# A GNN layer on one core: GpSimd's gathers of a pair of edge tiles wait for TensorE's product of two pairs back instead of VectorE's z of six pairs back

## The chip, the core and the metric

One core of a Trainium2 chip runs the whole kernel. The metric is device time in microseconds (us). Differences of about 0.5% (2.7 us here) can just be told from no change.

## What is computed

A pre-normalised graph layer over 1250 nodes of 512 features and 20000 edges, sorted by their target node. Cut to what matters here:

```python
h = relu(layernorm(x))                         # 1250 x 512
msg = relu(h[src] + edge_attr @ W_edge + b_edge)   # 20000 x 512
aggr = segment_sum(msg, dst)
h2 = (1 + eps) * h + aggr
# then two dense layers with layer norm and gelu, a feed-forward block, residuals
```

## The kernel before

The kernel has a start (normalise the nodes, write the table of `h + b_edge` to memory, plan the node windows), an **edge stage** and a dense stage. The change touches the edge stage alone, which runs from about 27 us to 284 us of the span.

The edges are cut into 157 tiles of 128. Four tiles are a group (40 groups), two tiles are a **pair** (79 pairs). Pair q is half `p = q % 2` of group `gr = q // 2`. For each pair:

- GpSimd issues two indirect DMAs (the **gathers**, L620), one per tile; each fetches 128 rows of 2 KB (256 KB) of the table into `rows`. `rows` has `RING = 3` groups, so six pairs: pair q writes where pair q-6 stood.
- TensorE makes the edge attributes' **product** (`embed`, L1399) into one of three PSUM places, `ps_u[0]`, `ps_u[1]`, `ps_t[1]` in turn, so that rows of a product name `ps_u`, `ps_u`, `ps_t` for three pairs running. Its last matmul raises `emb_done[p]` (L1418). Before it, TensorE waits for VectorE's z of three pairs back (L1406), which frees the place.
- VectorE adds product and rows: **z** (`add_rows`, L1071). It waits for `rows_in`, for `emb_done[p] >= gr + 1` and for its own low half of three pairs back, and raises `z_done`.
- ScalarE takes the positive part as `msg_hi` (L846), VectorE what is left as `msg_lo` (L1177), and TensorE sums both into the nodes' window through a one-hot matrix (L1431).

ScalarE's `msg_hi` of the first pair of group g waits for z of that pair and for TensorE's product of the second pair of the same group (`wait_scattered`, `emb_done[1] >= g + 1`), since that product stands behind an older sum in TensorE's order.

The program of each engine is written out in order, and each engine works in that order. TensorE's order in a step is: sum of an older second pair, product (g+1, 1), product (g+2, 0), sum of an older first pair. VectorE's is z, an older `msg_lo`, z, an older `msg_lo`. GpSimd has nothing but gathers in this stage (L616 to L622), two per pair, and one wait ahead of each pair. The first group's rows come straight from `x` (L579); pairs 2 to 78 go through the loop.

SyncE loads the attributes, 512 KB for each four pairs, and the first weights; these transfers share the DMA engines with the gathers.

Of the kernel before, what the change touches and what calls it, by code (L numbers as in the profile page):

```python
# [11 lines left out]
RING = 3  # L12
# [76 lines left out]
def fixed(gr):  # L89
    return Group(gr, gr % ATTRS, gr // RING, gr // ATTRS)  # L90


def build(nc, A, out):
# [10 lines left out]
    with ctx:  # L104
# [3 lines left out]
        def sem(name):  # L108
            return ctx.enter_context(nc.semaphore(name))
# [167 lines left out]
        emb_done = [sem("emb_done0"), sem("emb_done1")]  # L277
        z_done, msg_hi_done, msg_lo_done = (sem(n) for n in ("z_done", "msg_hi_done", "msg_lo_done"))
# [37 lines left out]
        def plan_words(engine, gr, c, n=1):  # L316

            _, words = nc.values_load_multi_w_load_instructions(
                plan[0:1, ds(gr, 1), c:c + n].rearrange("p a c -> p (a c)"), engines=[engine], min_val=0, max_val=(1 << 24) - 1,
                skip_runtime_bounds_check_because="the plan is built of fields of fixed widths")  # L320
            return words
# [244 lines left out]
        def _(pool):  # L566
# [48 lines left out]
            pool.wait_ge(table_saved, 16 * (XC + 1))  # L615
            for e in range(DIRECT, TILES):  # L616
                group, pair_now = fixed(e // TPG), e % TPG // 2
                if e % 2 == 0 and e // 2 >= 2 * RING:
                    pool.wait_ge(z_done, e // 2 - 2 * RING + 1)
                g.indirect_dma_start(rows[:, group.r, e % TPG, :], None, gather_table[:, :],  # L620
                                     bass.IndirectOffsetOnAxis(src_idx[:, e:e + 1].bitcast(u32), 0)
                                     ).then_inc(rows_in[group.slot(pair_now)], 16)  # L622
# [67 lines left out]
        def _(act):  # L690
# [117 lines left out]
            def open_next(gr):  # L808

                hi, _, number = spans_of(gr)  # L810
                prefill(hi, number)
# [881 lines left out]
```

## Time and profile before

| | us |
|---|---|
| median of 3 runs | 537.75 |
| lowest and highest run | 535.06, 537.98 |
| the profiled execution | 532.09 |
| its span, first to last instruction | 528.9 |
| mean granted clock of TensorE | 0.968 |

The profile names TensorE's matmuls PE and its weight loads PEld; DVE is VectorE, ACT is ScalarE, POOL is GpSimd. Over the span PE is busy 90%, DVE 74%, ACT 59%, POOL 52%. The ends of PE's rows are modelled by the profiler; starts are recorded. A gather's row on POOL is the issue of the transfer, not the transfer. In brackets at a row's end stands the idle time of the engine ahead of it and what is thought to have ended it; "remote" is a semaphore that the view ascribes to none of the engines' rows, "issue" is that nothing is seen to be waited for.

### The profile page before, as it was taken

How to read it: one execution, taken by the hardware profiler on the slowest of the kernel's cores; microseconds unless marked ns; L12 is line 12 of the kernel's file. 1: busy time of each engine (PE TensorE's matmuls, PEld its weight loads, DVE VectorE, ACT ScalarE, POOL GpSimd, SP SyncE). 2: the span in 40 equal slices, each digit the busy share in tenths (PEclk: the TensorE clock that was granted, in tenths of full speed). 3: DMA queues.
4: the chain of work that ended last, by engine and by line, in shares of the span. 5: the costliest groups of instructions: out<-in, count | busy, mean ns of one | idle time of the engine just before them, and what ended most of it. 6: DMA issues, size and time to landing. Idle time of an engine off the chain costs nothing.

```text
span 528.9 us, 7365 instructions
## 1 busy us (share of the span) xinstructions
PE 476.7 (90%) x1927; PEld 344.6 (65%) x1928; DVE 392.4 (74%) x561; ACT 310.4 (59%) x594; POOL 273.2 (52%) x297
## 2 busy tenths in 40 slices
PE   6659889889979889798888999999999999999994
PEld 2225455546546555465556888888888889888884
DVE  6994878977967859685986577777999866662565
ACT  5855657877766768795793555555666656013000
POOL 5577667776767656576500345533554453330252
PEclk9959799999989989999999999999999999999998
DMA  8977787768667667676603733143551231130122
GB/s 283 354 225 235 235 289 236 245 192 261 209 185 241 184 183 220 183 234 180 174 2 129 273 97 120 81 160 99 159 159 42 61 99 61 40 120 0 41 80 79
DMA packets 31430, 85.27 MB, mean 161 GB/s; under 512 B 4609, under 2 KB 4945, under 8 KB 31378
## 3 DMA queue, kind: packets, MB, share of 16 engines
q0 software_dynamic: 12560, 41.17, 26.0%
q1 hardware_dynamic: 18576, 43.34, 24.7%
q8 instruction: 21, 0.34, 0.3%
q14 instruction: 31, 0.25, 0.1%
q10 hardware_dynamic: 242, 0.17, 0.1%
HBM read 72.08 MB, written 5.24 MB: 146 GB/s over the span
## 4 chain that ended last, share of the span: by engine, by line
PE 75%; DVE 11%; issue 5%; ACT 3%; another core or an unknown queue 2%; DMA 2%; ACTq 1%; POOL 1%; DVEq 0%; POOLq 0%
PE ps_u L1397 12%; PE ps_u L1395 12%; PE ps_t L1431 12%; PE ps_u L1396 12%; PE ps_u L1413 9%; DVE z L1071 5%; PE ps_t L1397 4%; PE ps_t L1413 4%; PE ps_t L1395 4%; PE ps_t L1396 4%; DVE msg_lo L1177 3%; PE ps_t L1549 2%; DMA rows<-in_x,src_idx 1%; ACT xin L708 1%
## 5 line engine op out<-in xcount | busy, mean ns | idle before, releaser
L620 POOL DMA_INDIRECT rows<-gather_table,src_idx x153 | 162.5, 1062 | 73.0 <-issue 47.9
L846 ACT ACTIVATE msg_hi<-z 128x1024 fp32r<-128x1024 f32 (+1 forms) x79 | 82.3, 1042 | 38.5 <-remote 20.9
L1177 DVE SCALAR_TENSOR_TENSOR msg_lo<-z,msg_hi 128x1024 fp32r<-128x1024 f32 (+1 forms) x79 | 95.4, 1209 | 3.9 <-ACT msg_hi L846 2.4
L1413 PE MATMUL ps_u<-we_raw,attr_raw 128*128 128x512 f32 x134 | 73.6, 658 | 25.3 <-DVE z L1071 17.8
L638 POOL TENSOR_TENSOR var_eps<-mv,eps_t 128x1 f32<-128x1 f32 x40 | 20.0, 500 | 144.1 <-ACT squares L918 86.2
L1071 DVE TENSOR_TENSOR z<-ps_u,rows 128x1024 f32<-128x1024 f32 (+1 forms) x53 | 64.3, 1213 | 35.2 <-remote 14.6
L1431 PE MATMUL ps_t<-msg_lo,onehot 128*128 128x512 f32 x149 | 60.8, 408 | 5.7 <-issue 3.7
L1395 PE MATMUL ps_u<-w_hi,lhs_lo 128*128 128x512 f32 x160 | 64.4, 403 | 1.6 <-DVE lhs_lo L1239 1.6
L1397 PE MATMUL ps_u<-w_hi,lhs_hi 128*128 128x512 f32 x160 | 62.7, 392 | 0.0
L1396 PE MATMUL ps_u<-w_lo,lhs_hi 128*128 128x512 f32 x160 | 62.3, 389 | 0.0
L1413 PEld LDWEIGHTS ps_u<-we_raw,attr_raw 128*128 128x128 f32 x134 | 26.5, 207 | 52.2 <-issue 41.8
L1431 PE MATMUL ps_t<-msg_hi,onehot 128*128 128x512 f32 x149 | 60.3, 405 | 0.0
L769 ACT ACTIVATE apart<-iota,neg_rel_last 128x128 f32<-128x128 f32 x157 | 49.7, 387 | 0.0
L647 POOL TENSOR_TENSOR w_lo<-w_raw,w_hi 128x512 f32 (+1 forms) x24 | 32.3, 1346 | 18.8 <-ACT w_hi L908 14.1
L1071 DVE TENSOR_TENSOR z<-ps_t,rows 128x1024 f32<-128x1024 f32 x26 | 31.8, 1222 | 10.8 <-PE ps_u L1397 8.3
L1431 PEld LDWEIGHTS ps_t<-msg_lo,onehot 128*128 128x128 f32 x149 | 29.3, 197 | 14.4 <-issue 7.9
L918 ACT ACTIVATE squares<-work,neg_shift 128x512 f32<-128x512 f32 (+1 forms) x30 | 25.9, 863 | 21.6 <-DVE neg_mean L1264 21.5
L1413 PE MATMUL ps_t<-we_raw,attr_raw 128*128 128x512 f32 x66 | 33.9, 613 | 2.5 <-DVE z L1071 2.4
L1269 DVE SCALAR_TENSOR_TENSOR work<-ps_u,b 128x1024 f32<-128x1024 f32 (+1 forms) x20 | 19.1, 957 | 22.5 <-PE ps_u L1397 22.1
L1395 PEld LDWEIGHTS ps_u<-w_hi,lhs_lo 128*128 128x128 f32 x160 | 30.1, 188 | 7.7 <-DVE lhs_lo L1239 1.8
L1397 PEld LDWEIGHTS ps_u<-w_hi,lhs_hi 128*128 128x128 f32 x160 | 30.0, 188 | 6.6
L1395 PE MATMUL ps_u<-ff_in_hi,w_lo 128*128 128x512 f32 (+2 forms) x96 | 34.1, 355 | 0.0
(191 smaller groups left out, 1003.7 us busy)
## 6 DMA issues: line engine op xcount, KB each, us to landing
attr_raw<-in_attr_t SPq DMA_DIRECT2D x20, 512.0 KB
w_raw<-in_W SPq DMA_DIRECT2D x24, 256.0 KB, 2.7
tile_in<-mid SPq DMA_DIRECT2D x10, 512.0 KB, 3.5
res<-in_x SPq DMA_DIRECT2D x20, 256.0 KB, 2.7
xin<-in_x SPq DMA_DIRECT2D x5, 512.0 KB, 5.6
out<-work SPq DMA_DIRECT2D x10, 256.0 KB, 2.0
rows<-gather_table,src_idx POOLq DMA_INDIRECT x153
gather_table<-tab SPq DMA_DIRECT2D x4, 512.0 KB, 4.7
```

The source lines that it names most:

```text
L620: g.indirect_dma_start(rows[:, group.r, e % TPG, :], None, gather_table[:, :], bass.IndirectOffsetOnAxis(src_idx[:, e:e + 1].bitcast(u32), ...
L647: g.tensor_tensor(w_lo[1 - s % 2][:, cols], w_raw[:, p, :], w_hi[1 - s % 2][:, cols].bitcast(f32), ALU.subtract).then_inc(w_lo_done, 1)
L769: last = a.activation(apart[:, e, :], iota[:, 0:P], ACT.Square, bias=neg_rel_last[:, ds(g.gr, 1), e:e + 1].rearrange("p a e -> p (a e)"))
L846: a.activation(pair(msg_hi, g, p), summed(g, p), ACT.Relu).then_inc(msg_hi_done, 1)
L918: a.activation(squares[:, first:first + width], x, ACT.Square, bias=neg_shift[:, slot:slot + 1], scale=float(width) ** -0.5, accum_out=mv[ ...
L1071: v.tensor_tensor(summed(g, p), embedded(g, p), rows[:, g.r, 2 * p:2 * p + g.in_pair(p), :].rearrange("p a d -> p (a d)"), ALU.add).then_i ...
L1177: v.scalar_tensor_tensor(pair(msg_lo, g, p), summed(g, p), 0.0, pair(msg_hi, g, p).bitcast(f32), ALU.max, ALU.subtract).then_inc(msg_lo_do ...
L1395: t.matmul(o, lhs[1][cols], rhs[0][rcols], start=first, stop=False)
L1396: t.matmul(o, lhs[0][cols], rhs[1][rcols], start=False, stop=False)
L1397: return t.matmul(o, lhs[0][cols], rhs[0][rcols], start=False, stop=last)
L1413: last = t.matmul(o[:, e * D:(e + 1) * D], attr_raw[:, g.k, (2 * p + e) * P:(2 * p + e + 1) * P], we_raw[:, :], start=alone_in_bank, stop= ...
L1431: last = t.matmul(summed_in(bank), selection[:, e, :], m[:, g.r, e * D:(e + 1) * D], start=False, stop=(e == end and m is msg_hi), skip_gr ...
```

## The change

Only the wait ahead of the gathers of a pair is another one. Before, from pair 6 on, GpSimd waited for z of pair q-6, the last reader of the place in `rows`. Now it waits, from pair 2 on, until `emb_done[pair_now]` has reached `group.gr`: that is TensorE's product of the same half of the group before, pair q-2. That product itself could not begin before z of pair q-5, so the place in `rows` is free by then. No instruction of any engine moves; GpSimd alone has other waits, on pairs 2 to 5 new ones.

```diff
             for e in range(DIRECT, TILES):
                 group, pair_now = fixed(e // TPG), e % TPG // 2
-                if e % 2 == 0 and e // 2 >= 2 * RING:
-                    pool.wait_ge(z_done, e // 2 - 2 * RING + 1)
+                if e % 2 == 0:
+                    pool.wait_ge(emb_done[pair_now], group.gr)
                 g.indirect_dma_start(rows[:, group.r, e % TPG, :], None, gather_table[:, :],
```

## Rows read from the trace of the kernel before

**Rows 1.** Windows: stretch, length, busy us (and count) of PE, PEld, DVE, ACT, POOL, clock, DMA.

```profile
76.00:274.00 198.00, 175.73 (x589) 110.83 (x590) 157.91 (x144) 149.94 (x302) 127.12 (x119) 0.98 0.67 199
262.00:274.00 12.00, 11.84 (x45) 8.15 (x44) 10.50 (x10) 9.39 (x20) 0.07 (x1) 1.00 0.13 41
```

**Rows 2.** VectorE's z, 40 to 274 us: idle before it, us and times.

```profile
  remote: 15.2, 6
  PE ps_u L1397: 13.3, 5
  PE ps_t L1397: 4.3, 1
  PE ps_t L1413: 3.8, 1
```

**Rows 3.** Waits of TensorE's products: us in total, times, longest.

```profile
PE ps_u L1413 <- DVE z L1071: 11.5, 8, 2.4
PE ps_t L1413 <- DVE z L1071: 2.4, 1, 2.4
...
PE ps_u L1413 <- issue: 2.4, 1, 2.4
```

**Rows 4.** Timeline, 66 to 79 us, all engines: start, length, instruction.

```profile
69.48 1.23 DVE L1071 TENSOR_TENSOR z<-ps_u,rows 128x1024 f32<-128x1024 f32 x1
69.81 0.40 PE L1397 MATMUL ps_u<-we_hi,attr_hi 128*128 128x512 f32 x1
70.04 1.02 PE L1413 MATMUL ps_t<-we_raw,attr_raw 128*128 128x512 f32 x2
72.99 0.95 POOL L620 DMA_INDIRECT rows<-gather_table,src_idx  x1 [0.30 <-issue]
73.45 1.88 PE L1413 MATMUL ps_u<-we_raw,attr_raw 128*128 128x512 f32 x4
75.32 1.23 DVE L1071 TENSOR_TENSOR z<-ps_u,rows 128x1024 f32<-128x1024 f32 x1 [2.98 <-remote]
75.32 1.06 ACT L846 ACTIVATE msg_hi<-z 128x1024 fp32r<-128x1024 f32 x1 [5.08 <-remote]
76.69 1.10 PE L1413 MATMUL ps_u<-we_raw,attr_raw 128*128 128x512 f32 x2 [1.36 <-DVE z L1071]
76.81 1.68 POOL L620 DMA_INDIRECT rows<-gather_table,src_idx  x1 [2.87 <-DVE z L1071]
77.81 1.23 DVE L1071 TENSOR_TENSOR z<-ps_t,rows 128x1024 f32<-128x1024 f32 x1
```

**Rows 5.** Timeline of GpSimd, 57 to 74 us: first gathers after a stop.

```profile
58.28 1.68 POOL L620 DMA_INDIRECT rows<-gather_table,src_idx  x1 [0.71 <-DVE z L1071]
60.27 0.94 POOL L620 DMA_INDIRECT rows<-gather_table,src_idx  x1 [0.30 <-issue]
61.51 0.95 POOL L620 DMA_INDIRECT rows<-gather_table,src_idx  x1 [0.30 <-issue]
```

**Rows 6.** Timeline, 167 to 175 us, all engines.

```profile
167.06 0.40 PE L1397 MATMUL ps_u<-we_hi,attr_hi 128*128 128x512 f32 x1
...
169.97 0.95 POOL L620 DMA_INDIRECT rows<-gather_table,src_idx  x1 [0.30 <-issue]
...
173.16 1.22 DVE L1071 TENSOR_TENSOR z<-ps_u,rows 128x1024 f32<-128x1024 f32 x1 [3.85 <-PE ps_t L1413]
```

**Rows 7.** Timeline, 28 to 56 us, all engines: the first pairs.

```profile
29.69 3.75 PE L1413 MATMUL ps_u<-we_raw,attr_raw 128*128 128x512 f32 x4 [6.34 <-DVE z L1071]
...
34.34 1.28 POOL L620 DMA_INDIRECT rows<-gather_table,src_idx  x1 [0.30 <-issue]
...
37.18 1.49 POOL L620 DMA_INDIRECT rows<-gather_table,src_idx  x1 [0.30 <-issue]
...
41.53 0.39 PE L1397 MATMUL ps_u<-we_hi,attr_hi 128*128 128x512 f32 x1
...
44.65 0.39 PE L1397 MATMUL ps_u<-we_hi,attr_hi 128*128 128x512 f32 x1
...
53.15 1.22 DVE L1071 TENSOR_TENSOR z<-ps_u,rows 128x1024 f32<-128x1024 f32 x1 [6.04 <-remote]
```

**Rows 8.** DMA issues: KB each, median us from issue to landing.

```profile
w_raw<-in_W SPq DMA_DIRECT2D x24, 256.0 KB, 2.7
...
gather_table<-tab SPq DMA_DIRECT2D x2, 256.0 KB, 5.3
```

## The prediction

> **What bounds the kernel now.** I read the windows of the edge stage first. Between 76 and 274 us TensorE (PE) is busy 175.73 of 198.00 us, VectorE (DVE) 157.91, GpSimd (POOL) 127.12 [rows 1]. So PE is nearest to being the bound, and it sits idle 22.3 us. In the last 12 us, when the gathers are over, PE is busy 11.84 of 12.00: without gathers around it the same code runs without a gap.
>
> Next, who keeps whom waiting. VectorE's z sits idle ahead of it 36.6 us in 13 stops (15.2 + 13.3 + 4.3 + 3.8), each ended by "remote" or by a product of PE [rows 2]. PE's products in turn wait for z (11.5 + 2.4 us) and once 2.4 us for nothing that is seen: 16.3 us [rows 3]. That is a ring: PE's product, z, PE's next product. GpSimd's gathers are at first sight outside of it.
>
> The timeline tells what happens in a stop [rows 4]. z of pair 12 starts at 69.48 and ends at 70.71. The product of pair 13 has its last row at 69.81, for 0.40 us. The rows of pair 13 were fetched by gathers issued from 58.28 to 61.21 [rows 5]; the slowest 256 KB transfer that I know of lands 5.3 us after its issue [rows 8], so they lie there by about 66.5. Yet z of pair 13 starts at 75.32, and in the same moment ScalarE's `msg_hi` of pair 12 starts. These two share one condition only, `emb_done[1]` at 7, the signal of the product of pair 13. So the signal was there 5.1 us after the product's rows end. Pair 45 repeats it: last product row 167.06 + 0.40, z at 173.16, 5.7 us late [rows 6]. And pair 6: product 45.04, z 53.15 [rows 7], 8.1 us late. The 13 stops of [rows 2] are this event, about every sixth pair.
>
> After a stop VectorE catches up: 75.32 to 77.81, so 2.49 us a pair [rows 4]. But z of pair 13 and of pair 45 lie 97.84 us apart, 3.06 us a pair. At that pace PE works 175.73 / 198.00 of 3.06 = 2.72 us a pair. So the stage loses some 0.3 us a pair to late signals.
>
> Why are they late? GpSimd, when nothing holds it, gives a gather each 1.25 us (0.95 + 0.30), a pair in 2.50 [rows 5]. It streams up to five pairs ahead of the need, then stops because z of six pairs back is late. Its last gather before the stop ends at 73.94 and the late signal comes at 75.32; in the other place they are at 170.92 and 173.16 [rows 4, 6]. So the signal comes 1.4 to 2.2 us after GpSimd has fallen silent. In [rows 1] there is no lateness where no gathers are. My reading is that PE's signals are held up while gathers follow one another unbroken. I can't prove it from this trace: GpSimd's stop is itself a consequence of z being late, so that the order of the two may be chance.
>
> **The change, part by part.**
>
> It removes the wait for z of pair q-6 and puts in a wait for the product of pair q-2. No instruction moves, so all that changes is when GpSimd starts each gather, and behind the waiting gather stand only gathers. Who waits for them in the end is z.
>
> *The start.* The new waits of pairs 2 to 5 cost nothing: the product of pair 3 ends at 33.44 and the gather of pair 5 starts at 34.34 [rows 7], and the earlier three have more room. The gather of pair 6 went at 37.18; now it waits for the product of pair 4, whose last row ends at 41.92. It would land near 42.2 + 1.68 + 0.30 + 0.95 + 2.7 = 47.8, against a z of pair 6 that began at 53.15. If its signal is then no longer late, that stop of 6.04 us is gone; if it is, nothing is lost.
>
> *The steady part.* GpSimd no longer runs five pairs ahead but at most two beyond the last signalled product. When a signal is late it stops at once. What it costs: a gather that truly waited takes 1.68 instead of 0.95 us and begins 0.26 us after what it waited for (z ends 76.55, gather 76.81 [rows 4]). A pair then takes 0.26 + 1.68 + 0.30 + 0.95 = 3.19 us if every pair stops, 2.50 if none, and half way 2.85, beside PE's 2.72. The work that covers it is PE's own.
>
> *The gain, from both sides.* Nothing at least, if the lateness stays. At most the 16.3 us of [rows 3], all of PE's waits for z; the 22.3 us of idle PE is the outer bound. The new gate doesn't prevent a late signal, it reacts to one, and GpSimd's pair is somewhat above PE's. With GpSimd's pair at 2.85 beside PE's 2.72 it stands on the edge of keeping up; clearly below, I would take the whole 16.3, clearly above, nothing. I take half: -8.1 us.
>
> *Landing.* A gather now begins close ahead of its need. From the signal of pair q-2 to rows in place takes 0.26 + 1.68 + 0.30 + 0.95 + 2.7 = 5.9 us, or 8.5 with 5.3 [rows 8]; two products of PE take 5.4 at 2.72. So rows land 0.5 us (to 3.1) after the product of pair q can be there. PE needs that z only for the product of three pairs on, which hides it; with that cover gone it is 0.5 us a pair, up to 36 us in 72 pairs. I count it at nothing in the sum.
>
> The sum: the profiled execution took 532.09 (span 528.9), so 532.09 - 8.1 = 524.0. The median of the runs shown, 537.75, stands 5.66 above that execution; on it, 537.75 - 8.1 = 529.6.
>
> One page speaks against my reading. The Trainium skill, "Perfetto Trace Analysis", section "Tensor Engine Instruction (MATMUL, LD_WEIGHTS)", says that the end shown for a matmul is estimated from its size, and that its semaphore is pushed only after PSUM has acknowledged the writes. By that rule the 5.1 us may be PE's own arrears behind the modelled end, and the sum would be 537.75 instead of 529.6. The trace bears it out in part (ends are modelled there); that the last 12 us show no lateness stands against it.
>
> **The rivals.**
>
> *A, the lateness is PE's own.* The rows of PE then stand too early, PE is busy all the time, and the pace of 3.06 us a pair is its true pace, by contention or otherwise, wherever the gathers begin. For it: the stops come evenly, also where GpSimd had paused shortly before. Against it: 11.84 of 12.00 at the end, and PE's 16.3 us of waits for z. The change moves nothing: -1 to +2 us, 537 to 540.
>
> *B, full recovery.* Signals are on time because GpSimd is never five pairs ahead: all 16.3 us of [rows 3] are gone, 521.5; with 22.3, 515.5. For it: the pace at the end. Against it: GpSimd's pair at 2.85 is not below PE's 2.72.
>
> *C, slower.* Signals are as late as before, and now the gather hangs on them. Before, rows were long in place when a late signal came, and z of the next two pairs followed at 2.49 us each, that of pair q+2 4.98 us after the signal. Now the gather of pair q+2 starts only at the signal, so its z begins 5.9 us after it (8.5 with a slow landing): 0.9 to 3.5 us a stop. With 14 stops (the 13 of [rows 2] and one in reserve) that is 12.7 to 49 us if all of it comes through to PE; I take the lower, as the 24 loads of [rows 8] land in 2.7 and only two stores in 5.3, and get +12.7, 550. It decides from three stops on (2.7 us). For it: the ring gets a member more, and GpSimd loses its lead of ten us. Against it: PE has three places for products.
>
> **How the numbers follow.** My forecast, half of the waits gone, has .45, with its own range of -3 to -13 us (525 to 535). B has .11, A .25, C .19. A difference below 0.5%, 2.7 us, can't be told from none. Faster: .45 + .11 = .56; same: .25; slower: .19. The range goes from 517 (between the two values of B) to 543 (A, and a C with six stops); left out are the larger part of C and the outermost of B, together under .2.
>
> **What would show it.** Step by step: (1) z's idle time ended by "remote" or a product falls from 36.6 us in 13 stops to under 20, and z of the sixth pair begins near 48 instead of 53.15. (2) Many more gathers of 1.68 us, and GpSimd's waits in the edge stage named PE's products instead of z. (3) PE's busy share between 76 and 274 us rises from 89% to over 92%. (4) A last product row and a z that starts over 5 us later with `msg_hi` beside it would no longer be found, or seldom.
>
> What would make it wrong: z and `msg_hi` still starting together some 5 us behind the product's rows with GpSimd silent for long (then A, or C if z waits for rows besides); or z held back by rows that land after their product in pair after pair.

## The result and the profile after

| | before | changed |
|---|---|---|
| median of 8 runs, us | 537.18 | 517.41 |
| lowest and highest run | 535.06, 538.48 | 517.2, 519.54 |
| the profiled execution | 532.09 | 516.98 |
| its span | 528.9 | 514.9 |

The ratio is 0.9644, 95% interval 0.9623 to 0.9665: 19.8 us faster, where 8.1 were forecast. The sign was right; the size was more than doubled.

The first view to read is the page's summary of the chain that ended last, by engine, first of the kernel before and then of the changed one.

```profile
PE 75%; DVE 11%; issue 5%; ACT 3%; another core or an unknown queue 2%; DMA 2%; ACTq 1%; POOL 1%; DVEq 0%; POOLq 0%
```

```profile
PE 41%; POOL 22%; issue 11%; DVE 10%; DMA 7%; ACT 6%; another core or an unknown queue 2%; ACTq 1%; POOLq 0%; DVEq 0%; SPq 0%
```

GpSimd was 1% of the chain and is 22% now, DMA went from 2% to 7%. The chain now runs through the gathers, which it hardly touched before.

Windows of the changed kernel, columns as in [rows 1]:

```profile
76.00:262.00 186.00, 169.68 (x576) 105.52 (x574) 153.93 (x141) 147.17 (x294) 133.04 (x122) 1.00 0.71 217
```

PE is busy 91.2% of it (88.8% in [rows 1]), and the mean granted clock is 1.00, where it was 0.98. A second profile of the changed kernel (span 512.3) has 0.98 in this window, and a second one of the kernel before has 0.95. What VectorE's z waited for between 40 and 262 us, against [rows 2]:

```profile
  DMA rows<-gather_table,src_idx: 19.1, 15
  issue: 5.5, 4
  remote: 3.8, 4
  PE ps_u L1397: 2.6, 2
```

"Remote" and products together fell from 36.6 us in 13 stops to 6.4 in 6, but 19.1 us of waiting for gathered rows stand there that were not there before: 15 short waits of 1.3 us in place of 13 long ones. Who PE and GpSimd waited for between 40 and 262 us, against [rows 3]:

```profile
PE ps_u L1413 <- DVE z L1071: 4.8, 4, 1.5
...
PE ps_t L1413 <- DVE z L1071: 2.6, 2, 1.6
```

```profile
POOL rows L620 <- issue: 41.1, 134, 0.6
POOL rows L620 <- remote: 15.9, 8, 2.4
POOL rows L620 <- PE ps_u L1397: 4.4, 2, 4.1
```

PE's waits for z fell from 13.9 to 7.4 us. GpSimd is stopped only 11 times or so (13 times before, by z); its other idle time is the 0.30 us between gathers.

Late signals are still there. Timeline of the changed kernel, 86 to 93 us, columns as in [rows 4]:

```profile
86.71 0.40 PE L1397 MATMUL ps_u<-we_hi,attr_hi 128*128 128x512 f32 x1
...
89.03 0.95 POOL L620 DMA_INDIRECT rows<-gather_table,src_idx  x1 [0.30 <-issue]
...
89.46 0.40 PE L1397 MATMUL ps_u<-we_hi,attr_hi 128*128 128x512 f32 x1
...
90.40 1.22 DVE L1177 SCALAR_TENSOR_TENSOR msg_lo<-z,msg_hi 128x1024 fp32r<-128x1024 f32 x1
...
92.11 1.23 DVE L1071 TENSOR_TENSOR z<-ps_u,rows 128x1024 f32<-128x1024 f32 x1
92.12 1.06 ACT L846 ACTIVATE msg_hi<-z 128x1024 fp32r<-128x1024 f32 x1 [2.10 <-remote]
92.29 0.95 POOL L620 DMA_INDIRECT rows<-gather_table,src_idx  x1 [2.31 <-remote]
```

The products of pairs 21 and 22 have their last rows at 86.71 and 89.46. Three engines start together at 92.1 to 92.3: the signal of pair 21 came 4.9 us after its rows. But GpSimd stood still from 89.98 on, and VectorE had an older `msg_lo` to do until 91.62, so that z lost 0.5 us, not 5.

To count them, I took each product's signal from the trace's record of semaphores and set it against the end of the product's last row. Some signals are missing in the records, so the number found is given. "Late" is over 1 us; late signals of neighbouring pairs are one event.

| kernel | found | late | events | sum of lateness, us |
|---|---|---|---|---|
| before | 62 | 34 | 10 | 158 |
| before, second profile | 59 | 32 | 10 | 155 |
| changed | 59 | 19 | 11 | 57 |
| changed, second profile | 51 | 21 | 10 | 55 |

The events are as many as before, but each is much shorter. The prediction took the 13 stops of [rows 2] for one event each; by the signals there are 10, with 34 late signals.

In the same records VectorE's and ScalarE's signals are on time. In the kernel before, from 40 to 250 us, no signal found of VectorE's z (39) or `msg_lo` (35) or of ScalarE's `msg_hi` (40) comes over 0.02 us after its row. And TensorE goes on starting rows while a signal of its own is out: in the rows above, the last row of pair 22's product starts at 89.46, before the signal of pair 21 at 92.0.

### The profile page after: what moved, and what is told of

Its sections match the earlier page's. It is cut to its first block, busy times and chain, and to the rows that moved or that the text cites. A ratio compares the mean times of both kernels' runs of the same rounds, so it can differ in the third digit from the quotient of the medians.

```text
span 514.9 us, 7366 instructions
## 1 busy us (share of the span) xinstructions
PE 468.9 (91%) x1927; PEld 338.8 (66%) x1928; DVE 391.7 (76%) x561; ACT 311.9 (61%) x594; POOL 277.0 (54%) x297
## 4 chain that ended last, share of the span: by engine, by line
PE 41%; POOL 22%; issue 11%; DVE 10%; DMA 7%; ACT 6%; another core or an unknown queue 2%; ACTq 1%; POOLq 0%; DVEq 0%; SPq 0%
POOL rows L620 20%; PE ps_u L1395 7%; PE ps_u L1397 7%; PE ps_u L1396 7%; PE ps_u L1413 4%; PE ps_t L1395 3%; PE ps_t L1397 3%; PE ps_t L1396 3%; PE ps_t L1431 3%; DMA rows<-gather_table,src_idx 2%; DVE work L1254 2%; DMA w_raw<-in_W 2%; DMA rows<-in_x,src_idx 1%; PE ps_t L1549 1%
## 5 line engine op out<-in xcount | busy, mean ns | idle before, releaser
L620 POOL DMA_INDIRECT rows<-gather_table,src_idx x153 | 166.3, 1087 | 64.0 <-issue 43.4
L1413 PE MATMUL ps_u<-we_raw,attr_raw 128*128 128x512 f32 x134 | 71.7, 642 | 19.0 <-DVE z L1071 12.5
L1431 PE MATMUL ps_t<-msg_lo,onehot 128*128 128x512 f32 x149 | 59.0, 396 | 3.4 <-issue 1.5
L1431 PE MATMUL ps_t<-msg_hi,onehot 128*128 128x512 f32 x149 | 58.5, 393 | 0.0
L1269 DVE SCALAR_TENSOR_TENSOR work<-ps_u,b 128x1024 f32<-128x1024 f32 (+1 forms) x20 | 19.1, 957 | 22.4 <-PE ps_u L1397 22.1
L1431 PEld LDWEIGHTS ps_t<-msg_lo,onehot 128*128 128x128 f32 x149 | 28.0, 188 | 12.5 <-issue 6.4
L969 ACT ACTIVATE ff_full<-ps_u 128x512 f32<-128x512 f32 (+2 forms) x24 | 12.6, 525 | 36.0 <-PE ps_u L1397 36.0
```

The source lines that it names most:

```text
L1413: last = t.matmul(o[:, e * D:(e + 1) * D], attr_raw[:, g.k, (2 * p + e) * P:(2 * p + e + 1) * P], we_raw[:, :], start=alone_in_bank, stop= ...
L1431: last = t.matmul(summed_in(bank), selection[:, e, :], m[:, g.r, e * D:(e + 1) * D], start=False, stop=(e == end and m is msg_hi), skip_gr ...
```

## The experiments

All times are medians, ratios against the kernel before on the same chip with a 95% interval.

**The kernel before, again.** No edit.

> The kernel before once more, for a second profile: the first profiled execution took 532.09 us where the median of its runs is 537.2. If the first profile was a lucky one, this one takes 535 to 538 us and shows more or longer stops of VectorE's z than 36.6 us in 13. If 532 is what a profiled execution takes, it is 532 again, and the changed kernel's gain inside a profile is 15 us, not 20.

Measured: 536.13, span 534.0. The first profile lies 4 us below this one, and this one is nearer to the median. Windows of this second profile from z of pair 6 to z of pair 78, and of the changed kernel for the same pairs:

```profile
56.49:280.84 224.35, 198.11 (x647) 125.77 (x647) 177.37 (x161) 165.19 (x328) 139.29 (x133) 0.95 0.67 201
```

```profile
47.00:262.44 215.44, 195.99 (x664) 121.61 (x662) 176.92 (x161) 167.73 (x330) 154.18 (x142) 1.00 0.72 222
```

That splits the 19.1 us between the spans 534.0 and 514.9. Pair 6 comes 9.5 us sooner (56.49 - 47.00). The 72 pairs after it take 8.9 us less (224.35 - 215.44): PE idles 19.5 us in place of 26.2, and it is busy 2.1 us less at a mean clock of 1.00 in place of 0.95. The rest of the program gives 0.7. Against the first profile before, the same split of 14.0 us is 6.15, 6.99 and 0.86.

**The parts of the change.** The new wait for pairs 2 to 11 alone, and from pair 12 on alone:

```diff
+                if e % 2 == 0 and e // 2 < 12:
+                    pool.wait_ge(emb_done[pair_now], group.gr)
+                elif e % 2 == 0:
+                    pool.wait_ge(z_done, e // 2 - 2 * RING + 1)
```

> The new wait ahead of the gathers of pairs 2 to 11 alone, the old one (z of six pairs back) from pair 12 on. If each part of the edge stage gives its own share, the gain here is that of the start: z of pair 6 began at 53.15 us before and at 47.00 after, 6.2 us, so 537.2 - 6.2 = 531. If the start is what matters (a rush of gathers there that is never made good), it is 518. If the steady part makes good what the start loses, it is 537.

> The old wait up to pair 11, the new one from pair 12 on: the other half. If the shares add, 537.2 - (19.8 - 6.2) = 523.6 us. If the start is what matters, 537; if the steady part alone brings all, 518.

Measured: the start alone 1.0054 (1.0011 to 1.0097), the rest alone 0.9731 (0.9662 to 0.9799). The shares do not add. In the kernel with the start alone, z of pair 6 and z of pair 78 stand here:

```profile
46.34 1.23 DVE L1073 TENSOR_TENSOR z<-ps_u,rows 128x1024 f32<-128x1024 f32 x1 [0.42 <-DMA rows<-gather_table,src_idx]
...
278.16 0.69 DVE L1073 TENSOR_TENSOR z<-ps_u,rows 128x512 f32<-128x512 f32 x1
```

Pair 6 is 7 to 10 us sooner than in the two profiles before, pair 78 lies between them (275.58 and 280.84): the whole lead was lost again. The start counts only if the rest keeps it.

**Lead, or whose signal.** A wait for z of four and of three pairs back; a wait for the product of three pairs back:

```diff
+                if e % 2 == 0 and e // 2 >= 4:
+                    pool.wait_ge(z_done, e // 2 - 4 + 1)
```

```diff
+                if e % 2 == 0 and e // 2 >= 3:
+                    pool.wait_ge(emb_done[1 - pair_now], (e // 2 - 3) // 2 + 1)
```

> A wait for VectorE's z, as before, but of four pairs back in place of six. It tells whether the lead of the gathers counts or whose signal they wait for. Theory L (lead): GpSimd running five pairs ahead is what makes the stops long; with two pairs less lead most of the gain comes with a wait for z too, 519 to 525 us. Theory S (signal): only a wait for TensorE's own signal, which stops GpSimd while a signal is late, does it; a wait for z of four pairs back then gives 533 to 540 us.

> A wait for z of three pairs back: after a late product signal of pair q it lets the gathers out up to pair q+2, just as the kernel that waits for the product of three pairs back does. If silence is what counts, it takes as long as that one, 520 to 528 us; if only a wait for TensorE's own signal helps, it stays near the 532 us of four pairs back.

> The new kind of wait, but for the product of three pairs back. If what counts is that GpSimd falls silent soon after a signal is late, one pair more may go out meanwhile (2.5 us), and each stop is that much longer: 11 stops by about half of 2.5 us in PE, 520 to 528 us. If only the kind of signal counts, 516 to 519.

Measured: z of four back 0.9914 (0.9874 to 0.9955), 130 us of lateness in 58 found; z of three back 0.979 (0.9729 to 0.9851), 76 us in 60; the product of three back 0.9647 (0.9578 to 0.9716), 110 us in 53. Less lead helps with z's signal too, so lead counts; yet three back by product beats three back by z, although both let the gathers out up to pair q+2 while the signal of pair q is late. My "silence" reading expected these two to be equal, and they are not. But the pair doesn't single silence out: z of a pair comes after its product, so a wait for z lets every gather out later. With z of three back, z waits for rows as well, between 40 and 262 us:

```profile
  remote: 11.5, 4
  DMA rows<-gather_table,src_idx: 10.3, 8
```

With the product of three back it has no such wait for rows, and 18.2 us in 11 stops for "remote" and products (22.2 in 8 with z). Three back and two back by product are level: the one has more lateness, the other waits more for rows (none against 19.1 us).

**Without gathers.** In the first kernel SyncE loads as many bytes by plain transfers in place of the gathers (other rows of the table), behind the same wait for z of six pairs back; in the second the gathers of pairs 6 to 78 are left out, and VectorE adds old rows; in the third GpSimd writes zeros in their place (one cut of each edit):

```diff
+                        sp.dma_start(rows[:, group.r, e % TPG, :], gather_table[e % 9 * P:(e % 9 + 1) * P, :]
+                                     ).then_inc(rows_sp[group.slot(pair_now)], 16)
```

```diff
-            for e in range(DIRECT, TILES):
+            for e in range(DIRECT, TPG * RING):
```

```diff
+                if e >= TPG * RING:
+                    g.memset(pause_t[:, :], 0.0).then_inc(paused, 1)
+                    pool.wait_ge(paused, e - TPG * RING + 1)
+                    continue
```

> The old wait (z of six pairs back), but from pair 2 on SyncE loads 128 neighbouring rows of the table for each tile by plain transfers in place of GpSimd's gathers: same bytes, same place, other rows, so the messages are other ones. Theory G (GpSimd's gathers keep TensorE's signals back): no product signal is over 1 us late, and the time is 512 to 519 us. Theory D (any such traffic does it) or A (TensorE's own arrears): the signals are as late as before and it takes 530 us or more.

> The gathers of pairs 6 to 78 are left out with VectorE's waits for them (it adds old rows). Theory G and theory D: no late signals, PE works through, 72 pairs at its 2.75 us in place of 3.09, so about 24 us less than before, 510 to 515 us. Theory A (TensorE's own arrears behind its modelled rows): the signals are as late as before, 530 us or more.

> As the kernel without gathers from pair 6 on, but GpSimd fills a 128 x 1024 tile with zeros in place of each gather left out (the wait for z of six pairs back as before). If it is GpSimd's being busy that keeps TensorE's signals back, they are late again and it takes 515 to 535 us; if it is the gathers' transfers that GpSimd sets up, 484 to 490 us as without them.

Measured: 485.96 (0.9098, 0.9022 to 0.9174), 485.66 (0.9092, 0.9019 to 0.9165) and 486.86 (0.9104, 0.902 to 0.9188). All three are far below what was expected of the best case, and equal. Of 77, 76 and 77 signals found not one is later than 0.02 us. Windows with plain transfers, and without any:

```profile
76.00:230.00 154.00, 153.94 (x543) 101.72 (x542) 145.72 (x133) 141.35 (x282) 0.00 (x0) 1.00 0.75 243
```

```profile
76.00:230.00 154.00, 154.00 (x544) 102.19 (x542) 145.83 (x133) 139.48 (x280) 0.00 (x0) 1.00 0.16 46
```

PE has no gap at all, with the DMA engines busy 75% or 16%. So it is not the number of bytes, not GpSimd's being busy, and not arrears that PE has without gathers: it is GpSimd's gathers. Theory G is shown, theories D and A have fallen. What in a gather does it (its indirect rows, its issue by GpSimd, its queue) is not taken apart.

**Half of the gathers, the old wait.** From pair 6 on the second tile of each pair is not fetched, and VectorE adds old rows for it.

```diff
+                if e % 2 and e // 2 >= 2 * RING:
+                    continue
```

> The old wait, but from pair 6 on only the first tile of each pair is fetched (the second adds old rows). If a late signal comes after so many gathers (before: one event in 6.8 pairs, 13.6 gathers), there are half as many events and the time is about half way from 535 to 485, 505 to 515 us. If events come by pairs or by time, they stay at 10 or 11, but each lasts shorter since GpSimd is through with its gathers in half the time.

Measured: 489.42 (0.9152, 0.9067 to 0.9236). Not half of the gain, nearly all: of 69 signals found 2 are late. GpSimd's gathers stand here:

```profile
99.64 1.68 POOL L622 DMA_INDIRECT rows<-gather_table,src_idx  x1 [0.81 <-DVE z L1073]
102.13 1.68 POOL L622 DMA_INDIRECT rows<-gather_table,src_idx  x1 [0.81 <-DVE z L1073]
```

One gather in 2.5 us does next to no harm, two in 2.5 us do. This kernel also moves half the bytes; the plain transfers above show that all the bytes alone do none.

**One product back.**

```diff
+                    pool.wait_ge(emb_done[1 - pair_now], (e // 2 - 1) // 2 + 1)
```

> The new kind of wait, one product back. Nothing streams ahead, so late signals are at their shortest; but from the signal to rows in place it takes 5.3 to 5.9 us, z of pair q cannot start sooner than that behind the product of pair q-1, and TensorE has places for three products. If TensorE's signals alone count, 510 to 517 us; if the gather's own time on the path takes over, 525 to 550 us.

Measured: 521.52 (0.9765, 0.9689 to 0.9841). 8 late signals of 49 found, 15 us in all, the fewest of any kernel with all gathers and a wait alone. What z waited for between 40 and 262 us:

```profile
  DMA rows<-gather_table,src_idx: 32.8, 23
  issue: 5.8, 4
  PE ps_u L1397: 1.7, 1
```

The waits for rows went from 19.1 to 32.8 us: here the gather's own time is on the path, and it takes back a part of the gain. In order of lead, the lateness found is 15, 57 and 110 us with the product of one, two and three back, and 76, 130 and 158 us with z of three, four and six back: the fewer gathers may go out past a missing signal, the shorter the events. The time is least at two and three back, as shorter leads pay in waits for rows.

**GpSimd slowed by hand, the old wait.** Ahead of each pair's gathers GpSimd fills 256 columns with zeros; in another kernel 16 columns:

```diff
+                    g.memset(pause_t[:, k % 4 * 256:(k % 4 + 1) * 256], 0.0).then_inc(paused, 1)
```

> The old wait, all gathers, and from pair 6 on a fill of 128 x 256 zeros by GpSimd ahead of each pair's two gathers, some 0.5 us (a fill of 1024 columns took 0.96): GpSimd cannot give pairs faster than about one in 3.0 us, so it doesn't rush after a stop, but the gathers and their mean number per time stay. If the rush of pairs in 2.50 us is what keeps the signals back, late signals go from 10 events of up to 8 us to few and short ones, and the time falls to 515 to 525 us. If the number of gathers does it, whatever their pace, the events stay and it takes 530 to 545.

> The old wait and a fill of 16 columns instead of 256 ahead of each pair's gathers: GpSimd's pair costs about 0.3 us less than in the paced kernel, some 2.75 us. If any break in the row of gathers lets TensorE's signals through, late signals stay away and GpSimd's pace is all that counts: 505 to 518 us. If it is the slower pace that does it, late signals come back and it takes 525 to 537 us.

Measured: 525.06 (0.9807, 0.9746 to 0.9869) and 533.9 (1.0021, 0.9981 to 1.006). GpSimd with the long fill and with the short one:

```profile
120.14 0.33 POOL L626 MEMSET pause_t<- 128x256 f32 x1
120.63 0.95 POOL L627 DMA_INDIRECT rows<-gather_table,src_idx  x1 [0.17 <-POOL pause_t L626]
121.89 1.00 POOL L627 DMA_INDIRECT rows<-gather_table,src_idx  x1 [0.30 <-issue]
122.88 0.33 POOL L626 MEMSET pause_t<- 128x256 f32 x1
```

```profile
107.03 0.14 POOL L626 MEMSET pause_t<- 128x16 f32 x1
107.34 0.96 POOL L627 DMA_INDIRECT rows<-gather_table,src_idx  x1 [0.18 <-issue]
108.61 0.95 POOL L627 DMA_INDIRECT rows<-gather_table,src_idx  x1 [0.30 <-issue]
109.54 0.14 POOL L626 MEMSET pause_t<- 128x16 f32 x1
```

With the long fill a pair takes 2.74 us at the quickest, and 7 signals of 53 found are late, 37 us. With the short one it takes 2.51, as before, and 31 of 59 are late, 165 us. So a small break changes nothing, a longer one that also slows the rush does; the length of the break and the pace are not told apart here. The wait for z of six pairs back is the same in both: most signals can be on time without the new wait. But GpSimd is now busy 158.6 of 186 us, and z waits 27.0 us for rows between 40 and 262.

**Other places for the wait.** Each gather with a wait of its own (the pair's first for the product of three back, its second for that of two back), beside the changed kernel; and the short fill with three back:

```diff
+                if e % 2:
+                    pool.wait_ge(emb_done[pair_now], group.gr)
+                elif e // 2 >= 3:
+                    pool.wait_ge(emb_done[1 - pair_now], (e // 2 - 3) // 2 + 1)
```

> The first gather of a pair waits for the product of three pairs back, the second for that of two back: half way between two kernels that both stand at 0.964 to 0.965 of before. If shorter late signals (two back) and earlier rows (three back) trade evenly, it is the same, 514 to 519 us; if there is an optimum between, 508 to 513.

> The changed kernel again, beside the one with the divided wait: 0.964 of before, and in its profile some ten events of late signals of up to 5 us, as in its first profile.

> The short fill from pair 2 on together with the wait for the product of three pairs back. If the two remedies add (breaks against late signals, the gate against the start's and each remaining stop), 500 to 512 us, faster than the changed kernel; if they do the same thing twice, 512 to 520.

Measured: divided 0.9617 (0.9566 to 0.9668), the changed kernel 0.9619 (0.9575 to 0.9663), short fill 0.9726 (0.9657 to 0.9796). No version that computes the same is shown to be faster than the changed kernel.

## Why the prediction was wrong

**The mechanism.** That late product signals hold up the stage, and that GpSimd's gathers cause them, was read rightly and is shown (no late signal without gathers, 10 events with them). That a break in the gathers lets the signals through was not borne out for a short break. Rival A fell: the change moved the time, and without gathers PE has no arrears. By the rule of the Trainium skill quoted in the prediction ("Perfetto Trace Analysis", "Tensor Engine Instruction (MATMUL, LD_WEIGHTS)") the end shown for a matmul is an estimate, behind which arrears could stand. The runs without gathers show the signal 0.01 us (median) after that end, so there the estimate holds. With gathers, rows that go on starting speak for a late signal rather than a late matmul; that is argued, not shown.

**The step that failed** is the sum: "I take half" of the 16.3 us that PE's products wait, with 22.3 as the outer bound. The half itself was about right: PE's waits for z went from 13.9 to 7.4 us in the first profile (from 22.7 to 7.6 in the second profiles). But the term stood for all that the change gives, and that was 19.1 us between two profiles. Three things were missing or too small in it.
- The start. I gave "that stop of 6.04 us is gone" no term of its own; only PE's gap of 2.4 us in [rows 3] stood for it. Pair 6 came 6.15 us sooner than in the first profile before, 9.5 than in the second. Start and rest hang together, as the two partial kernels show: alone they give 1.0054 and 0.9731, together 0.9644.
- The profiled execution. I carried a bound from an execution of 532.09 over to a median of 537. In the second profile before, PE's products waited 22.7 us for z, not 13.9; the longest of these waits, 6.0 us, is the start's stop again, so that this point and the one before share it:

```profile
PE ps_u L1413 <- DVE z L1071: 20.4, 8, 6.0
...
PE ps_t L1413 <- DVE z L1071: 2.3, 1, 2.3
```

- The clock. Over the 72 pairs its mean was 0.97 and 0.95 in the two profiles before, and 1.00 and 0.98 in the two of the changed kernel. I had not priced that. It goes with 2.1 us less of PE's busy time in the split above; that the clock causes them is not shown by a run of its own.

The outer bound was wrong in kind too: I took PE's busy 2.72 us a pair as its need. Without gathers a pair takes 2.6 us and the kernel 486, some 50 us less. What was to be had was over twice the bound.

**The four signs.** (1) z's idle time by "remote" and products fell to 6.4 us and pair 6 began at 47.00: as forecast, but waits for rows of 19.1 us came in their place. (2) "Many more gathers of 1.68 us" failed: between 76 and 262 us some 15 gathers took about 1.68 us before and 2 do now; the mean is 1.09 us (133.0 us for 122), hardly more than before. GpSimd's wait is mostly met already, so that my price of 3.19 or 2.85 us a pair did not apply. Its 13 stops on z are gone: 3 are named products, 8 "remote". (3) PE's share is 91.2% up to 262 us and 90.0% in the window named, not over 92%. (4) "No longer found, or seldom" failed: 10 to 11 events remain. The change shortens them, from some 156 to some 56 us in all.

**Landing.** I put waits for rows at nothing, "PE needs that z only for the product of three pairs on". With 19.1 us they showed on VectorE, and PE's waits for z fell all the same: the cover held at two back. At one back it gave out (11.4 us of PE's waits for z). Rival C had that mechanism; its place is one product back, and even there the kernel stayed 2.4% faster than before.

**What now bounds it.** GpSimd's gathers between 76 and 262 us (count, busy us, mean ns, idle time ahead of them by what ended it):

```profile
L620 POOL DMA_INDIRECT rows<-gather_table,src_idx x122 | 133.0, 1091 | 48.9 <-issue 34.7 <-remote 13.6 <-PE ps_u L1397 0.3
```

1.09 + 0.30 us a gather are 2.78 a pair without a stop, beside 2.72 of PE (195.99 / 72); a pair takes 2.99 (215.44 / 72). So GpSimd and PE are about equally near to the bound, and what each loses to the other stands on top. That the gathers alone are the bound is not shown. With the product of three back, which takes the same time, z waits for no rows and GpSimd is 2% of the chain:

```profile
PE 38%; DVE 19%; ACT 17%; issue 12%; ACTq 6%; DMA 4%; POOL 2%; another core or an unknown queue 2%; DVEq 0%; POOLq 0%; SPq 0%
```

There the longer lateness takes the place of the waits for rows.

**Open.** What in a rush of gathers keeps TensorE's signals back and not VectorE's or ScalarE's, why an event comes about every seventh pair in both kernels, and whether z's waits for rows are all that puts three back by z behind three back by product.

## What to carry to other kernels

When several engines start in one moment with no row ending there, look for the signal that they share, and set its time against the end of the row that raises it. What a stop costs is more than the waits that name it: carry it through to a fixed late point, such as a given pair, in two profiles, and look at the clock after it. A producer's rush can be harmful in itself, and a wait that keeps it from running far ahead can pay although it waits for nothing that is needed; the lead to choose is where late signals and late data cost least together.

## What was not expected of the hardware

TensorE's product signals came up to 5.2 us late in the changed kernel's first profile and up to 11.7 us before while GpSimd issued gathers at one in 1.25 us, and within 0.02 us of the row's end when the same bytes came by plain transfers, and also when GpSimd wrote zeros in place of the gathers; at one gather in 2.5 us 2 of 69 were late. No signal found of VectorE's z or ScalarE's `msg_hi` was late in the kernel before. Pairs in 2.51 us gave 31 late signals of 59, pairs in 2.74 us 7 of 53.
